# Two PSUM banks for the FFN outputs, two for the side work, a new order of its parts, and the bias of V added at eviction

## The chip, the cores and the metric

The kernel runs on one core of one Trainium2 chip. The metric is device time in microseconds (us), as the median of several runs; the profile is one execution of the same program, recorded by the hardware profiler. The engines are PE (TensorE, matmuls), DVE (VectorE), ACT (ScalarE), POOL (GpSimd, which here issues the indirect DMAs) and SP (SyncE, which issues the plain DMAs). Each runs its own instructions in the order in which they are written; between engines only semaphores order the work. PSUM, where PE writes, has eight banks.

## The reference

Four batches of 1024 tokens, 128 features, float32. A half-weighted FFN, an attention and a second half-weighted FFN follow each other, each on the normalised input and added to x:

```python
x = x + 0.5 * ffn(layernorm(x))
x = x + attn(layernorm(x))            # qkv = x @ W_qkv.T + b_qkv; causal softmax; attn @ v
x = x + 0.5 * ffn(layernorm(x))

def ffn(x):                            # the same weights both times
    topv, topi = top_k(x @ router, 2)  # of 8 experts
    gates = sigmoid(topv)
    for each chosen expert e:          # on rows scaled by the gate
        out += (silu(r @ w_in[e]) * (r @ w_swiglu[e])) @ w_out[e]
    out += (silu(x @ w_in_shared.T) * (x @ w_swiglu_shared.T)) @ w_out_shared.T
```

## The kernel before

A unit u is one batch in one of the two FFNs: u = 0 to 3 are the first FFN of the four batches, 4 to 7 the second. A unit has 8 shared tiles (s) and 23 slot tiles for the routed experts (r), each of 128 rows. The 248 tiles are numbered g and run in the order s0 s1 r0 r1 s2 | r2 s3 | r3 s4 | r4 s5 | r5 r6 r7 s6 s7. At each bar lies the attention of one batch (batch 0 at the first bar). The stretch from one bar to the next is called a stage here; the table of bars is `ATTN_AT` (tiles 70, 101, 132, 163).

**A tile's way.** Step i of the program has four slots. PE computes the two mid products of tile i (L806 to L808, three passes with high and low parts of the operands), ACT applies silu (L733), DVE multiplies (L1265; the product is named wide for shared tiles and hid for routed ones). A routed tile also needs its input rows turned (PE L959, ACT L755, DVE L1045, rowsT) and its hidden product turned (PE L964, ACT L753, hidT). Three steps later PE computes the tile's output y (L943, four matmuls) into bank 4. DVE adds a shared tile's y to x (L1273), ACT copies a routed tile's y to the buffer yb (L741). Since there is one bank, y of tile g waits until the y of tile g-1 has been read.

**Side work.** Between the slots of the steps a list `SIDES` spreads the other work. ROUTE of a unit normalises x (stats, newton, ln), turns it (PE transposes, ACT high, DVE low), computes the scores, picks the two experts, ranks the rows, computes the slot numbers (DVE L1230), scales the rows (DVE L1176, xg) and the owner of each slot tile. ATTN_IN does the same norm for the attention and computes q and k (PE, ACT L721, DVE L1237) and v (PE L876, ACT copy L725). COMBINE adds the routed outputs to x in four DVE additions (L1251). A part stands at a place in quarter steps, divided by the speed of its list entry: the tables `ROUTE_ONLY`, `ATTN_IN_ONLY`, `NORM_PARTS`. Side work has PSUM banks 5, 6 and 7.

**Attention.** For each of 8 query tiles: scores (L806 to L808, L990), DVE row maximum (L1285), ACT exponent (L772), turns (L999), the product with v (L1011) and DVE's update of x (L1295). The scores of the first query tiles are computed between the last three y of the stage.

**POOL.** scatter(u) issues 16 indirect DMAs (L602) that write the scaled rows to their slots; gather(u) issues 16 (L615) that fetch the routed outputs back, after the two stores of the unit's yb have landed. add_bias(b), L626, adds V's bias to x, which is the same as adding it to v since each row of the attention weights sums to one. COMBINE's additions 0 and 1 need the first eight DMAs of a gather, 2 and 3 all sixteen. The order on POOL is written by hand:

```python
gather(0); scatter(2); add_bias(0)
gather(1); scatter(3); add_bias(1)
gather(2); scatter(4); add_bias(2)
```

**SP** loads the slots' rows in chunks of four tiles (xs) and stores yb in two parts per unit, in order.

Of the kernel before, what the change touches and what calls it, by code (L numbers as in the profile page):

```python
# [30 lines left out]
T = S // P  # L31
SLOT_TILES = S * K // P + E - 1
FC = F // P
# [27 lines left out]
MID_BANK, TURN_BANK, Y_BANK, SIDE_BANK = 0, 2, 4, 5  # L61
# [17 lines left out]
NORM_PARTS = ([(t // 2, "stats", t) for t in range(T)] + [(4, "aggregate", 0), (5, "aggregate", 1)]  # L79
              + [(6, "variance", 0), (7, "halve", 0), (8, "seed", 0)]  # L80
              + [(9 + n, "newton", n) for n in range(9)] + [(18, "mean", 0)]
              + [(20 + 2 * t, "ln", t) for t in range(T)]
              + [(32 + 8 * h, "transpose", h) for h in range(2)] + [(35 + 8 * h, "high", h) for h in range(2)])
LOW_PARTS = [(38 + 8 * h, "low", h) for h in range(2)]
ROUTE_ONLY = [(42, "score", 0), (43, "score", 1), (50, "score", 2), (51, "score", 3), (54, "score_hi", 0),
              (55, "score_add", 0), (56, "top", 0), (57, "top", 1), (58, "top_at", 0), (59, "top_at", 1),
              (60, "expert", 0), (61, "onehot", 0), (62, "member", 0), (63, "prefix", 0), (63, "gate_fix", 0), (64, "gate_in", 0),
              (65, "gate_inv", 0), (68, "rank", 0), (66, "gate_silu", 0),
              (72, "count_up", 0), (73, "gate", 0), (74, "tiles", 0), (75, "tiles_f", 0), (76, "ends", 0),
              (77, "starts", 0), (78, "start_slots", 0), (79, "slot_rank", 0), (80, "picked", 0), (81, "slot_sum", 0),  # L90
              (82, "slots", 0), (83, "owner_cmp", 0), (84, "owner_sum", 0), (85, "owner", 0),
              (75, "scale", 0), (77, "scale", 1), (79, "scale", 2), (81, "scale", 3)]
ATTN_IN_ONLY = ([(45 + 5 * c, "qk", c) for c in range(4)] + [(48 + 5 * c, "qk_out", c) for c in range(4)]
                + [(49 + 5 * c, "qk_low", c) for c in range(4)]
                + [(64 + 2 * c, "v", c) for c in range(4)] + [(68 + 4 * c, "v_out", c) for c in range(2)])
PARTS = {ROUTE: sorted(NORM_PARTS + LOW_PARTS + ROUTE_ONLY, key=lambda p: p[0]),
         ATTN_IN: sorted(NORM_PARTS + ATTN_IN_ONLY, key=lambda p: p[0]),
# [49 lines left out]
def routed_next(u):  # L147
# [26 lines left out]
         (223, COMBINE, 5, 1, "whole"),  # L174
         (244, COMBINE, 6, 1, "whole"))


def program():
# [32 lines left out]

    moments = [p for p in NORM_PARTS if p[1] not in ("ln", "transpose", "high", "low")]
    turning = sorted((p for p in NORM_PARTS + LOW_PARTS if p[1] in ("ln", "transpose", "high", "low")), key=lambda p: p[0])
    chosen = [(at - 40, what, k) for at, what, k in ROUTE_ONLY]

# [48 lines left out]
def build(nc, x_d, wqkv_d, bqkv_d, router_d, win_sh_d, wout_sh_d, wsw_sh_d, win_d, wsw_d, wout_d, out_d):  # L264
# [5 lines left out]
    with ExitStack() as ctx:  # L270
# [117 lines left out]
        bias_added, bias_scaled = sem("bias_added"), sem("bias_scaled")  # L388
# [41 lines left out]
        ps_scores = ps[:, SIDE_BANK + 2, 0:T * 2 * E].rearrange("p (t w e) -> p t w e", w=2, e=E)  # L430
        ps_rank = ps[:, SIDE_BANK + 2, RANK_COL:RANK_COL + T * E]
        ps_count = ps[:, SIDE_BANK + 2, COUNT_COL:COUNT_COL + E]
        ps_y = ps[:, Y_BANK, 0:D]

        def qk_bank(c):
            return SIDE_BANK + (2, 0, 1, 2)[c]

        def v_bank(c):
            return SIDE_BANK + c
# [36 lines left out]
        def wait_side_bank(eng, user, k):  # L476

            kind, u = side_user_before(user)
            if kind == ROUTE:
                eng.wait_ge(lnT_lo_done, 2 * u + k + 1)  # L480
            elif kind == ATTN_IN:
                eng.wait_ge(v_done, 2 * u + k + 1)
            elif kind == ATTN:
                eng.wait_ge(o_done, T * (u + 1))

        def wait_last_side_bank(eng, user):

# [102 lines left out]
        def _(pool):  # L590
# [29 lines left out]
            def add_bias(b):  # L620

                pool.wait_ge(biases_in, 16 * 2)
                for done in (ln_even, ln_odd):
                    pool.wait_ge(done, T // 2 * (NORMS.index((ATTN_IN, b)) + 1))
                to = x[:, b * T:(b + 1) * T, :]
                nc.gpsimd.tensor_tensor(to, to, bias_v[:].unsqueeze(1).to_broadcast([P, T, D]), ALU.add  # L626
                                        ).then_inc(bias_added, 1)

# [35 lines left out]
            add_bias(3)  # L664
# [11 lines left out]
        def _(act):  # L676
# [13 lines left out]
            def norm_part(kind, u, what, k):  # L690
# [7 lines left out]
                if what == "high":  # L698
                    act.wait_ge(lnT_ps, 2 * n + k + 1)
                    if kind == ATTN_IN:  # L700
                        if u >= 1:
                            act.wait_ge(o_ps, T * u)
                        nc.scalar.copy(attT[:, half(k)], ps[:, SIDE_BANK + k, :]).then_inc(attT_done, 1)
                    else:
                        if u >= 2:
                            act.wait_ge(mid_ps, last_shared(u - 2) + 1)
                        nc.scalar.copy(lnT_of(u)[0][:, half(k)], ps[:, SIDE_BANK + k, :]).then_inc(lnT_hi_done, 1)
# [7 lines left out]
            def attn_in_part(b, what, k):  # L715
# [7 lines left out]
                if what == "v_out":  # L723
# [612 lines left out]
```

## Time and profile before

| | us |
|---|---|
| runs | 595.45, 596.47, 597.33 (median 596.47) |
| profiled execution | 596.27, of which span 594.5 |
| mean granted clock of PE | 0.966 |
| busy: PE | 516.3 (87%) |
| busy: DVE | 372.5 (63%) |
| busy: ACT | 346.2 (58%) |
| busy: POOL | 261.8 (44%) |

The span is what the profile shows; 1.77 us of the execution lie around it. PE's share is the highest, but a share is a mean over stages that have different limits. The granted clock is given as a share of full speed. "Idle before" is the time in which an engine had nothing to run ahead of an instruction, and the name behind it is what ended that time.

### The profile page before, as it was taken

The numbers are of one execution on the slowest core, as the hardware profiler recorded it, in microseconds if no ns is written. First come the engines' busy times: TensorE is split into PE (matmuls) and PEld (weight loads), VectorE is DVE, ScalarE is ACT, GpSimd is POOL, SyncE is SP. The second block draws the span as 40 slices with busy tenths as digits, with TensorE's granted clock in tenths as the row PEclk, the third lists the DMA queues.
The fourth block names the chain that finished last, engine by engine and source line by source line (L and its number), as shares of the span: only waits on it lengthen the run. The fifth ranks groups of instructions, "written<-read, shape, count | busy, mean of one in ns | idle before, by whom it ended". The sixth has DMA issues, their size and how long they took to land.

```text
span 594.5 us, 11833 instructions
## 1 busy us (share of the span) xinstructions
PE 516.3 (87%) x3441; PEld 448.7 (75%) x3441; DVE 372.5 (63%) x1479; ACT 346.2 (58%) x1040; POOL 261.8 (44%) x279
## 2 busy tenths in 40 slices
PE   3666897998998999798998798998898989989991
PEld 2655696887777878687888687887787979879991
DVE  4876958678545775756765647757548574435462
ACT  4142475765565776255785365783457768767620
POOL 2055450177877400577200676101774017767064
PEclk9989899999999999899999799999799999999996
DMA  7922122433421220412122312123212135374143
GB/s 231 323 83 72 50 81 77 117 84 104 129 54 52 79 67 2 115 54 67 46 66 49 83 54 66 33 67 90 55 54 67 33 99 152 106 214 114 36 132 88
DMA packets 76556, 52.68 MB, mean 89 GB/s; under 512 B 5968, under 2 KB 72400, under 8 KB 76496
## 3 DMA queue, kind: packets, MB, share of 16 engines
q1 hardware_dynamic: 68304, 35.14, 20.8%
q0 software_dynamic: 8192, 16.79, 9.5%
q8 instruction: 31, 0.51, 0.4%
q14 instruction: 29, 0.24, 0.1%
HBM read 26.35 MB, written 25.56 MB: 87 GB/s over the span
## 4 chain that ended last, share of the span: by engine, by line
PE 57%; DVE 17%; issue 7%; POOL 7%; DMA 5%; ACT 4%; SPq 0%; POOLq 0%; DVEq 0%; ACTq 0%
PE ps L943 13%; PE ps L806 8%; PE ps L808 7%; PE ps L807 7%; PE ps L964 5%; POOL gath L615 5%; PE ps L1011 4%; PE ps L999 3%; POOL slots L602 3%; PE ps L959 2%; PE ps L869 2%; DVE xg L1176 2%; DVE x L1251 2%; DVE stats L1069 2%; PE ps L832 2%
## 5 line engine op out<-in xcount | busy, mean ns | idle before, releaser
L615 POOL DMA_INDIRECT gath<-slot_out,slot x128 | 122.6, 958 | 191.4 <-issue 142.3
L602 POOL DMA_INDIRECT slots<-xg,slot x128 | 126.4, 987 | 111.4 <-DVE slot L1230 73.3
L733 ACT ACTIVATE silu<-ps 128x256 f32<-128x256 f32 x248 | 95.8, 386 | 99.9 <-PE ps L808 99.1
L943 PEld LDWEIGHTS ps<-weights_out,hidT 128*128 128x128 f32 x736 | 107.7, 191 | 20.7 <-issue 7.7
L943 PE MATMUL ps<-weights_out,hidT 128*128 x736 | 114.4, 278 | 2.0 <-ACT yb L741 0.8
L1265 DVE TENSOR_TENSOR hid<-silu,ps 128x256 f32<-128x256 f32 x184 | 76.7, 417 | 43.3 <-ACT silu L733 42.2
L806 PE MATMUL ps<-weights,rowsT_hi 128*128 x184 | 89.4, 486 | 11.6 <-DVE rowsT_lo L1045 11.4
L1045 DVE TENSOR_TENSOR rowsT_lo<-ps,rowsT_hi 128x128 fp32r<-128x128 f32 x184 | 53.1, 289 | 62.2 <-ACT rowsT_hi L755 60.1
L753 ACT COPY hidT<-ps 128x256 f32<-128x256 f32 x184 | 68.5, 372 | 26.6 <-PE ps L964 20.7
L964 PE MATMUL ps<-ident,hid 128*128 128x128 f32 x368 | 71.0, 275 | 3.1 <-DVE hid L1265 3.0
L807 PE MATMUL ps<-weights,rowsT_lo 128*128 x184 | 73.2, 398 | 0.0
L808 PE MATMUL ps<-weights,rowsT_hi 128*128 x184 | 73.0, 397 | 0.0
L943 PE MATMUL ps<-weights_out,wide 128*128 128x128 f32 x256 | 49.7, 325 | 15.8 <-DVE x L1273 15.8
L741 ACT ACTIVATE yb<-ps 128x128 f32<-128x128 f32 x184 | 51.1, 278 | 16.6 <-PE ps L943 9.8
L755 ACT CAST rowsT_hi<-ps 128x128 fp32r<-128x128 f32 x184 | 50.2, 273 | 15.1 <-PE ps L959 15.1
L943 PEld LDWEIGHTS ps<-weights_out,wide 128*128 128x128 f32 x256 | 40.5, 225 | 23.1 <-DVE x L1273 21.9
L959 PE MATMUL ps<-ident,xs 128*128 128x128 f32 x184 | 51.0, 277 | 5.6 <-DMA xs<-slots 5.6
L964 PEld LDWEIGHTS ps<-ident,hid 128*128 128x128 f32 x368 | 45.6, 141 | 9.3 <-DVE hid L1265 6.8
L806 PEld LDWEIGHTS ps<-weights,rowsT_hi 128*128 128x128 f32 x184 | 35.1, 191 | 19.1 <-issue 18.5
L1265 DVE TENSOR_TENSOR wide<-silu,ps 128x256 f32<-128x256 f32 x64 | 26.7, 417 | 28.3 <-ACT silu L733 19.2
L806 PE MATMUL ps<-lnT_hi,weights 128*128 128x256 f32 x128 | 43.6, 341 | 0.0
L808 PEld LDWEIGHTS ps<-weights,rowsT_hi 128*128 128x128 f32 x184 | 35.1, 191 | 8.2
(131 smaller groups left out, 968.1 us busy)
## 6 DMA issues: line engine op xcount, KB each, us to landing
xs<-slots SPq DMA_DIRECT2D x40, 256.0 KB
slot_out<-yb SPq DMA_DIRECT2D x8, 768.0 KB, 4.5
slot_out<-yb SPq DMA_DIRECT2D x8, 704.0 KB, 4.4
x<-in_L_attn_x SPq DMA_DIRECT2D x4, 512.0 KB, 6.6
slots<-yb SPq DMA_DIRECT2D x4, 512.0 KB, 6.6
slots<-xg,slot POOLq DMA_INDIRECT x128, 2.2
gath<-slot_out,slot POOLq DMA_INDIRECT x128, 2.5
out<-x SPq DMA_DIRECT2D x8, 256.0 KB, 3.4
```

Source lines behind the costliest of these rows:

```text
L602: nc.gpsimd.indirect_dma_start(out=slots_d[u % 2][:, :], out_offset=bass.IndirectOffsetOnAxis(ap=slots[u % 3][:, k, t:t + 1], axis=0), in_ ...
L615: nc.gpsimd.indirect_dma_start(out=gath[:, u % 2, t, k, :], out_offset=None, in_=y_d[u % 2][:, :], in_offset=bass.IndirectOffsetOnAxis(ap= ...
L733: nc.scalar.activation(silu[:, i % 2, :], ps[:, MID_BANK + i % 2, 0:F], ACT.Silu).then_inc(silu_done, 1)
L753: nc.scalar.copy(hidT[:, n % TURNED_BUFS, :], turn_bank(n, 0, F)).then_inc(hidT_done, 1)
L806: nc.tensor.matmul(out, w_hi, m_hi, start=start, stop=False)
L807: nc.tensor.matmul(out, w_lo, m_hi, start=False, stop=False)
L808: return nc.tensor.matmul(out, w_hi, m_lo, start=False, stop=stop)
L943: last = nc.tensor.matmul(ps_y, hidden_of(g, c), out_weights_of(g, c), start=c == 0, stop=c == FC - 1)
L959: last = nc.tensor.transpose(ps[:, TURN_BANK + n % 2, F:F + P], xs[q % XS_BUFS][:, j % CHUNK, :], ident[:])
L964: last = nc.tensor.transpose(ps[:, TURN_BANK + n % 2, c * P:(c + 1) * P], hid[:, hidden % 2, c * P:(c + 1) * P], ident[:])
L1045: return nc.vector.tensor_tensor(out, whole, high.bitcast(F32), ALU.subtract)
L1265: nc.vector.tensor_tensor(to, silu[:, i % 2, :], ps[:, MID_BANK + i % 2, F:2 * F], ALU.mult).then_inc(hid_done, 1)
```

## The change

Four things are edited.

1. The outputs y take banks 4 and 5 in turn (`y_bank`, `y_of`), the last two tiles of a run both bank 4. y of tile g now waits for the reading of tile g-2, or of g-1 where both have one bank.
2. Side work has banks 6 and 7. Waits go with it: the second transposes wait for the low part of the first half (or for attT), q and k's later pieces for the low part two pieces earlier, v for the low parts of q and k, and the next user's first transposes for both v evictions.
3. The two tables of parts are written out. The second transposes, their high and low parts stand 1.5 to 2 units later, the scores of the second half 2, and all that follows the rank stands 2 units earlier. ROUTE of unit 6 starts at 144.5 with speed 1.3 (before 142.5 and 1.1), COMBINE of unit 5 at 222.5 (before 223).
4. add_bias is gone from POOL. DVE evicts v from PSUM and adds the bias (two instructions per batch), in place of ACT's copy. On POOL scatter(3) stands ahead of gather(1).

```diff
-MID_BANK, TURN_BANK, Y_BANK, SIDE_BANK = 0, 2, 4, 5
+MID_BANK, TURN_BANK, Y_BANK, SIDE_BANK = 0, 2, 4, 6
...
-         (142.5, ROUTE, 6, 1.1, "whole"),
+         (144.5, ROUTE, 6, 1.3, "whole"),
...
+        def y_bank(g):
+
+            left = min(end for end in ATTN_AT + (len(TILES),) if end > g) - 1 - g
+            return Y_BANK + (left >= 2 and left % 2 == 0)
...
             scatter(2)
-            add_bias(0)
+            scatter(3)
             gather(1)
-            scatter(3)
-            add_bias(1)
             gather(2)
             scatter(4)
-            add_bias(2)
             gather(3)
...
-                if what == "v_out":
-                    act.wait_ge(v_ps, 2 * b + k + 1)
-                    nc.scalar.copy(v[:, 4 * k:4 * k + 4, :], ps[:, v_bank(k), :].rearrange("p (t d) -> p t d", d=D)
-                                   ).then_inc(v_done, 1)
...
-                    if k == 1:
-                        pe.wait_ge(attT_done, 2 * b + 1)
-                    if k == 3:
-                        pe.wait_ge(qk_lo_done, 4 * b + 1)
+                    if k >= 1:
+                        pe.wait_ge(attT_done, 2 * b + 2)
+                    if k >= 2:
+                        pe.wait_ge(qk_lo_done, 4 * b + k - 1)
...
-                        pe.wait_ge(qk_lo_done, 4 * b + 2 + c)
+                        pe.wait_ge(qk_lo_done, 4 * b + 3 + c)
...
-                    if g > 0:
-                        wait_y_read(pe, g - 1)
+                    if g > 1:
+                        wait_y_read(pe, g - 1 if y_bank(g) == y_bank(g - 1) else g - 2)
...
+                if what == "v_out":
+                    dve.wait_ge(biases_in, 16 * 2)
+                    dve.wait_ge(v_ps, 2 * b + k + 1)
+                    nc.vector.tensor_tensor(v[:, 4 * k:4 * k + 4, :], ps[:, v_bank(k), :].rearrange("p (t d) -> p t d", d=D),
+                                            bias_v[:].unsqueeze(1).to_broadcast([P, 4, D]), ALU.add).then_inc(v_done, 1)
...
-                    if q == 0:
-                        dve.wait_ge(bias_added, b + 1)
```

On POOL the part of the program from gather(0) on reads, before (L615 is a gather's DMA, L602 a scatter's, L626 add_bias):

```order
L615 DMA gath<-slot_out,slot 128x128 x16
L602 DMA slots<-xg,slot 2944x128 x16
L626 TENSOR_TENSOR x<-x,bias_v 128x1024
L615 DMA gath<-slot_out,slot 128x128 x16
L602 DMA slots<-xg,slot 2944x128 x16
L626 TENSOR_TENSOR x<-x,bias_v 128x1024
L615 DMA gath<-slot_out,slot 128x128 x16
```

and after (L647 gathers, L634 scatters):

```order
L647 DMA gath<-slot_out,slot 128x128 x16
L634 DMA slots<-xg,slot 2944x128 x32
L647 DMA gath<-slot_out,slot 128x128 x32
L634 DMA slots<-xg,slot 2944x128 x16
L647 DMA gath<-slot_out,slot 128x128 x16
```

Thirty-two scatter DMAs now stand between gather(0) and gather(1), where 16 and one add_bias stood; gather(2) follows gather(1) at once.

On DVE the last shared tiles of the first stage after a bar (s3, just ahead of the attention of batch 1) read before (L1265 is the product wide, L1273 the addition of y, L1285 the first row maxima of the attention, the others parts of ROUTE):

```order
L1176 TENSOR_TENSOR xg<-ln,gate 128x512
L1265 TENSOR_TENSOR wide<-silu,ps 128x256
L1230 CAST slot<-slot_f 128x16
L1273 SCALAR_TENSOR_TENSOR x<-ps,x 128x128
L1194 TENSOR_TENSOR owner_cmp<-tiles_end,iota_j 1x184
L1199 TENSOR_REDUCE owner_f<-owner_cmp 1x23
L1204 TENSOR_SCALAR owner<-owner_f 1x23
L1265 TENSOR_TENSOR wide<-silu,ps 128x256
L1273 SCALAR_TENSOR_TENSOR x<-ps,x 128x128 x2
L1285 TENSOR_REDUCE nbias<-ps 128x1
```

and after (L1193 xg, L1287 wide, L1247 slot, L1295 the addition of y, L1307 the row maxima):

```order
L1193 TENSOR_TENSOR xg<-ln,gate 128x512
L1247 CAST slot<-slot_f 128x16
L1211 TENSOR_TENSOR owner_cmp<-tiles_end,iota_j 1x184
L1287 TENSOR_TENSOR wide<-silu,ps 128x256
L1216 TENSOR_REDUCE owner_f<-owner_cmp 1x23
L1295 SCALAR_TENSOR_TENSOR x<-ps,x 128x128
L1221 TENSOR_SCALAR owner<-owner_f 1x23
L1287 TENSOR_TENSOR wide<-silu,ps 128x256
L1295 SCALAR_TENSOR_TENSOR x<-ps,x 128x128 x2
L1307 TENSOR_REDUCE nbias<-ps 128x1
```

The parts of ROUTE have moved ahead by two or three places among the products; all of them still stand in front of the last wide. PE's order in the same place is unchanged.

On PE the stretch's last y and first scores read, after, with the semaphores that each waits for (L960 is y, L822 to L824 are products or scores):

```order
L960 MATMUL ps<-weights_out,wide 128x128 [waits shared_added]
L960 MATMUL ps<-weights_out,wide 128x128
L960 MATMUL ps<-weights_out,wide 128x128 [waits shared_added]
L960 MATMUL ps<-weights_out,wide 128x128
L822 MATMUL ps<-qkT_hi 128x256 [waits qk_lo_done,hid_done]
L823 MATMUL ps<-qkT_hi,qkT_lo 128x256
L824 MATMUL ps<-qkT_lo,qkT_hi 128x256
L1007 MATMUL ps<-before,masked 128x128
L960 MATMUL ps<-weights_out,wide 128x128 [waits shared_added,hid_done]
```

The rows are the same as before; what differs is the number that shared_added has to reach, one addition less than before at the first two of these y. The first scores wait for the last product (hid_done), before as after.

## Rows read from the trace of the kernel before

**Rows 1.** The page, chain that ended last: share of the span by engine.

```profile
PE 57%; DVE 17%; issue 7%; POOL 7%; DMA 5%; ACT 4%; SPq 0%; POOLq 0%; DVEq 0%; ACTq 0%
```

**Rows 2.** What PE waited for: us in total, times, longest us.

```profile
PE ps L943 <- DVE x L1273: 16.4, 20, 1.4
...
PE ps L943 <- ACT yb L741: 0.8, 1, 0.8
```

**Rows 3.** Timeline of PE, end of s3: start, us, instruction [idle before <-releaser].

```profile
244.87 0.71 PE L943 MATMUL ps<-weights_out,wide 128*128 128x128 f32 x4 [1.24 <-DVE x L1273]
...
247.65 1.22 PE L943 MATMUL ps<-weights_out,wide 128*128 128x128 f32 x4 [1.37 <-DVE x L1273]
249.26 1.22 PE L943 MATMUL ps<-weights_out,wide 128*128 128x128 f32 x4 [0.38 <-DVE x L1273]
250.13 0.56 PE L806 MATMUL ps<-qkT_hi 128*128 128x256 f32 x1
...
254.40 0.45 PE L806 MATMUL ps<-qkT_hi 128*128 128x384 f32 x1 [0.38 <-DVE x L1273]
```

**Rows 4.** Timeline of DVE in the same stretch.

```profile
240.30 0.42 DVE L1265 TENSOR_TENSOR wide<-silu,ps 128x256 f32<-128x256 f32 x1 [0.78 <-PE ps L943]
...
248.33 0.41 DVE L1265 TENSOR_TENSOR wide<-silu,ps 128x256 f32<-128x256 f32 x1
248.91 0.29 DVE L1273 SCALAR_TENSOR_TENSOR x<-ps,x 128x128 f32<-128x128 f32 x1 [0.16 <-PE ps L943]
```

**Rows 5.** Busy time in windows, granted clock (PEclk), DMA share, GB/s.

```profile
59.30:62.70 3.40, 3.40 (x15) 2.84 (x14) 3.30 (x12) 1.03 (x3) 0.00 (x0) 0.50 0.01 2
247.00:250.00 3.00, 1.97 (x7) 1.67 (x8) 1.97 (x8) 1.01 (x1) 2.39 (x3) 0.50 0.24 60
250.00:254.00 4.00, 4.00 (x20) 3.57 (x18) 1.30 (x4) 1.22 (x5) 3.08 (x4) 0.52 0.19 52
```

**Rows 6.** Timeline of POOL, gather(0) to the end of gather(1).

```profile
115.57 0.98 POOL L615 DMA_INDIRECT gath<-slot_out,slot  x1 [30.71 <-DMA slot_out<-yb]
...
135.63 1.03 POOL L602 DMA_INDIRECT slots<-xg,slot  x1 [0.30 <-issue]
...
156.01 2.39 POOL L626 TENSOR_TENSOR x<-x,bias_v 128x1024 f32<-128x1024 f32 x1
158.56 0.99 POOL L615 DMA_INDIRECT gath<-slot_out,slot  x1 [0.16 <-issue]
...
177.38 0.95 POOL L615 DMA_INDIRECT gath<-slot_out,slot  x1 [0.31 <-issue]
```

**Rows 7.** Timeline of DVE at COMBINE of unit 1, additions 1 to 3.

```profile
191.22 0.68 DVE L1251 TENSOR_TENSOR x<-x,gath 128x512 f32<-128x512 f32 x1
...
192.02 0.68 DVE L1251 TENSOR_TENSOR x<-x,gath 128x512 f32<-128x512 f32 x1
192.62 0.41 DVE L1265 TENSOR_TENSOR hid<-silu,ps 128x256 f32<-128x256 f32 x1
```

**Rows 8.** DMA issues from 105 to 205: count, KB each, median us to landing.

```profile
gath<-slot_out,slot POOLq DMA_INDIRECT x32, 2.5
```

**Rows 9.** Timeline of PE at the first routed tiles (r0).

```profile
58.50 0.33 PE L959 MATMUL ps<-ident,xs 128*128 128x128 f32 x1 [2.72 <-DMA xs<-slots]
...
64.58 0.71 PE L943 MATMUL ps<-weights_out,wide 128*128 128x128 f32 x4 [0.88 <-DVE x L1273]
...
69.32 0.71 PE L943 MATMUL ps<-weights_out,hidT 128*128 x4 [0.61 <-DVE x L1273]
```

**Rows 10.** Timeline of DVE ahead of scatter(0).

```profile
33.18 0.35 DVE L1105 TENSOR_SCALAR ln<-x,mv,rstd 128x128 f32<-128x128 f32 x1
```

**Rows 11.** Groups by line on DVE: busy, mean ns | idle before.

```profile
L1237 DVE SCALAR_TENSOR_TENSOR qkT_lo<-ps,bias_qk,qkT_hi 128x512 fp32r<-128x512 f32 x16 | 12.0, 749 | 2.2 <-ACT qkT_hi L721 1.9
...
L1045 DVE TENSOR_TENSOR lnT_lo<-ps,lnT_hi 128x512 fp32r<-128x512 f32 x16 | 10.9, 683 | 2.5 <-ACT lnT_hi L707 2.5
```

**Rows 12.** The same for ACT.

```profile
L725 ACT COPY v<-ps 128x512 f32<-128x512 f32 x8 | 4.7, 583 | 1.1 <-PE ps L876 1.1
```

More of the change, by code:

```diff
@@ L75 @@
 WIDE_BUFS = 6
[L79 to L97, printed above, removed]
+ROUTE_PARTS = [
+    (0, "stats", 0), (0, "stats", 1), (0, "stats", 2), (1, "stats", 3), (2, "stats", 4), (2, "stats", 5),
+    (3, "stats", 6), (3, "stats", 7), (4, "aggregate", 0), (5, "aggregate", 1), (6, "variance", 0),
+    (7, "halve", 0), (8, "seed", 0), (9, "newton", 0), (10, "newton", 1), (11, "newton", 2),
+    (12, "newton", 3), (13, "newton", 4), (14, "newton", 5), (15, "newton", 6), (16, "newton", 7),
+    (17, "newton", 8), (18, "mean", 0), (20, "ln", 0), (22, "ln", 1), (24, "ln", 2), (26, "ln", 3),
+    (28, "ln", 4), (30, "ln", 5), (32, "ln", 6), (32, "transpose", 0), (34, "ln", 7), (35, "high", 0),
+    (38, "low", 0), (42, "transpose", 1), (42, "score", 0), (43, "score", 1), (44.5, "high", 1),
+    (48, "low", 1), (52.5, "score", 2), (53, "score", 3), (54, "score_hi", 0), (55, "score_add", 0),
+    (56, "top", 0), (57, "top", 1), (58, "top_at", 0), (59, "top_at", 1), (60, "expert", 0),
+    (61, "onehot", 0), (62, "member", 0), (63, "prefix", 0), (63, "gate_fix", 0), (64, "gate_in", 0),
+    (64, "gate_silu", 0), (65, "gate_inv", 0), (68, "rank", 0), (70, "count_up", 0), (71, "gate", 0),
+    (72, "tiles", 0), (73, "tiles_f", 0), (73, "scale", 0), (74, "ends", 0), (75, "starts", 0),
+    (75, "scale", 1), (76, "start_slots", 0), (77, "slot_rank", 0), (77, "scale", 2), (78, "picked", 0),
+    (79, "slot_sum", 0), (79, "scale", 3), (80, "slots", 0), (81, "owner_cmp", 0), (82, "owner_sum", 0),
+    (83, "owner", 0)]
@@ L98 @@
+PARTS = {ROUTE: sorted(ROUTE_PARTS, key=lambda p: p[0]),
+         ATTN_IN: sorted(ATTN_IN_PARTS, key=lambda p: p[0]),
          COMBINE: [(2 * n, "add", n) for n in range(4)],
@@ L170, with p_chosen @@
          (134, ATTN_IN, 3, 1.2, "whole"),
-         (142.5, ROUTE, 6, 1.1, "whole"),
+         (144.5, ROUTE, 6, 1.3, "whole"),
          (163, COMBINE, 4, 1, "whole"),
          (165, ROUTE, 7, 1, "whole"),
-         (223, COMBINE, 5, 1, "whole"),
+         (222.5, COMBINE, 5, 1, "whole"),
          (244, COMBINE, 6, 1, "whole"))
+def p_chosen(what):
+    return what not in ("stats", "aggregate", "variance", "halve", "seed", "newton", "mean", "ln", "transpose", "high", "low")
 def program():
@@ L210, in side @@
         return start, speed, kind, u, PARTS[kind] if parts is None else parts
-    moments = [p for p in NORM_PARTS if p[1] not in ("ln", "transpose", "high", "low")]
-    turning = sorted((p for p in NORM_PARTS + LOW_PARTS if p[1] in ("ln", "transpose", "high", "low")), key=lambda p: p[0])
-    chosen = [(at - 40, what, k) for at, what, k in ROUTE_ONLY]
+    into = ("ln", "transpose", "high", "low")
+    ordered = PARTS[ROUTE]
+    turning = [p for p in ordered if p[1] in into]
+    moments = [p for p in ordered if p[1] in ("stats", "aggregate", "variance", "halve", "seed", "newton", "mean")]
+    chosen = [(at - 40, what, k) for at, what, k in ordered if p_chosen(what)]
     out.append((SETUP,))
@@ L702, in norm_part @@
                             act.wait_ge(o_ps, T * u)
-                        nc.scalar.copy(attT[:, half(k)], ps[:, SIDE_BANK + k, :]).then_inc(attT_done, 1)
+                        nc.scalar.copy(attT[:, half(k)], ps[:, SIDE_BANK, :]).then_inc(attT_done, 1)
                     else:
@@ L974, in attn @@
                     pe.wait_ge(hidT_done, len([g for g in range(end) if TILES[g][1] == EXPERT]))
-                    for k in range(2):
-                        wait_side_bank(pe, (ATTN, b), k)
+                    wait_y_read(pe, end - 3)
+                    wait_side_bank(pe, (ATTN, b), 0)
                     wait_last_side_bank(pe, (ATTN, b))
@@ L1109, in norm_part @@
                     dve.wait_ge(lnT_hi_done, 2 * u + k + 1)
[L1110 removed]
+                    low(lo[:, half(k)], ps[:, turned_bank(kind, u, k), :], hi[:, half(k)]).then_inc(lnT_lo_done, 1)
             def route_part(u, what, k):
```

63 lines of the change are left out of this document (38 added, 25 removed).

## The prediction

> **What bounds the kernel now.** I read the page's chain first. More than half of it is PE, and DVE and POOL have 17% and 7% [rows 1]. So PE sets most of the time, and what remains to be gained are the moments in which PE waits. The view of waits says how much of that belongs to the bank of y: 20 waits for DVE's addition of a shared tile, 16.4 us in all, and one wait of 0.8 us for ACT's copy of a routed tile [rows 2]. A second bank for y therefore has nothing to give in the 184 routed tiles. It can only help beside shared tiles.
>
> The timeline of PE then says where those 20 are. Three of them, 1.24, 1.37 and 0.38 us, lie at the end of s3, just ahead of the first scores at 250.13 [rows 3], and the same three stand at the ends of s4 and s5: 3 x 2.99 = 9.0 us. Three more lie where r0 begins, the first of 0.88 and the last of 0.61, 2.1 us together [rows 9]. The remaining 5.3 us lie before scatter(0) has ended or beside the last gather, where POOL decides and PE has time to spare.
>
> The windows show the second cost of this place: from 247 to 254 the granted clock is 0.50 to 0.52, which is the 1.2 GHz level, and one y takes 1.22 us in place of 0.71 [rows 3, 5]. DVE's timeline shows what else binds there. A gap of 0.78 us is at 240.30, and soon behind it DVE goes from one instruction to the next until the last wide product, 248.33 to 248.74 [rows 4]. The last y and the first scores cannot come before that product.
>
> Last I read POOL. From gather(0) at 115.57 to the end of gather(1) it issues without a pause [rows 6]. That stretch is the one that the change orders anew.
>
> **The change, part by part.** All durations are of the profiled execution, 596.27 us, which is 0.20 below the median.
>
> *scatter(3) ahead of gather(1), add_bias gone.* A gather takes POOL 135.63 - 115.57 = 20.06 us, a scatter 156.01 - 135.63 = 20.38 [rows 6]. After the change gather(1) begins at 115.57 + 20.06 + 2 x 20.38 = 176.39 instead of 158.56. Its sixteenth DMA is issued 177.38 - 158.56 = 18.82 later, at 195.21, the issue takes 0.95, and it lands 2.5 us after that [rows 6, 8]: 198.7. COMBINE's third addition needs all sixteen, and before it ran at 192.02 [rows 7]. That is 6.6 us too late. Behind the waiting addition on DVE stands the hid product of the stage's second routed tile [rows 7]. PE needs it for the turn of that tile and soon stands still. The removed add_bias is in this sum already (its 2.55 us would come on top).
>
> What comes off is what moves gather(0) itself. It waits for the second store of r0, so each gain in front of that store shifts all of this chain. One ln part of 0.35 us no longer stands in front of the slots on which scatter(0) waits [rows 10]. Of the 2.1 us of waits at the start of r0 about half should go, 1.05, since DVE is nearly full there (3.30 of 3.40 us [rows 5]). Together 1.4; bounds 0.35 and 2.5. So the second stage starts 6.6 - 1.4 = 5.2 us late, bounds 4.1 and 6.3. Whatever else is gained between 115 and 190, the first attention included, is swallowed by this wait, as POOL's issue alone sets its end.
>
> The clock after such a stop: at 58.50 PE had waited 2.72 us, and in the next 3.40 us the clock is 0.50 [rows 5, 9]. If that repeats, it costs between nothing (another engine is the bound there) and 1.7 us (half of 3.40). I take 1.0, as routed tiles are bound by PE.
>
> *Two banks for y.* At the ends of s3, s4 and s5 the last product still ends at 248.74 or a little earlier, as all parts of ROUTE still stand in front of it on DVE. But the two y that PE issues behind it now (y of the third and second last tile wait for nothing) are no longer late, and the scores can follow at 248.75 rather than 250.13: 1.38 us. The most is all waits there, 1.24 + 1.37 + 0.38 and the 0.38 before the third scores: 3.37 [rows 3]; it would need the full clock too. The least is nothing, if DVE is later by what PE gains. I take 2.0, nearer to the row of DVE, three times: 6.0 us. In routed tiles nothing is gained.
>
> *Two banks for side work.* The new waits are for low parts. Beside routed tiles the second transposes stand two units later than before, behind the low part that frees their bank, and I cost them at nothing; the cover is the part order itself. If it fails, PE waits with the next mid products queued behind it, up to the length of a low part, 0.68, or a qk one, 0.75 [rows 11], at six places of a stage (two second transposes, two pieces of q and k, two of v): up to 4.3 us a stage. I hold that end for the range's upper side.
>
> *V's bias on DVE.* Eight additions of 128x512 from PSUM. The nearest rows are 683 and 749 ns [rows 11], so 5.5 to 6.0 us of DVE in all, 1.5 per batch, against 8 x 583 ns freed on ACT [rows 12]. In batches 1 to 3 they fall among routed tiles, where DVE has free time; cost nothing, or 4.5 us if the cover were gone. In batch 0 the stop above hides them.
>
> *ROUTE 6 and COMBINE 5.* No row prices this; half a step either way is about 1 us. I take zero.
>
> Sum: 596.27 + 5.2 + 1.0 - 6.0 = 596.5, and 0.2 for the median: 596.7. No change, as the loss at one place and the gain at three others cancel.
>
> **The rivals.**
>
> *A. The clock comes back too (faster).* If PE's waits at the stage ends go wholly, there is no stretch at 0.50 and each stage gives 3.2 rather than 2.0. For it: the half clock follows the two longest waits of the stage [rows 3, 5]. Against it: DVE fills the stretch, so PE must still wait for products somewhere. With 2.0 in place of 1.4 in front of gather(0): 596.3 + 4.6 + 1.0 - 9.6 = 592.3.
>
> *B. gather(1) is not missed (faster).* PE's queue might hold enough work while DVE waits, or the additions could turn out to have time. Against it: hid stands right behind the addition [rows 7]. Then the first attention's gain counts as well: 596.3 - 1.4 - 4 x 2.0 = 586.9.
>
> *C. Late gather paid in full, banks idle (slower).* DVE is the bound at the stage ends: the products set the scores, wide for wide, and the second bank only moves PE's idle time from in front of y to in front of the next mid products. The half clock stays. Then g is 0 to 1 per stage, and with 6.3 + 1.0 at gather(1) the time is 596.3 + 7.3 - 1.5 = 602.1. It decides from a gain of less than 1.4 us per stage on (602.5 less three times that is 598.3). For it: DVE's row without a gap up to 248.74 [rows 4]. The Trainium skill's "TensorE: Matmul & The Clock Gate" (section "HAM oscillation — how this bites in real kernels") reports a kernel in which double buffering in PSUM gave no further gain once its loop kept PE fed; by that rule this would be the case here, with nothing from the banks, 596.3 + 5.2 + 1.0 = 602.5. No run here shows that yet; the trace of before has only one bank for y.
>
> **How the numbers follow.** A measurement of this kernel can tell 0.3%, 1.8 us. The forecast has 0.35, A 0.27, C 0.26, B 0.12. The forecast's own range is 594 to 599. The parts of the range: A and the forecast are inside, C up to 602; B alone is left out below, and the worst of C above. So 589.5 to 602.5. Faster: A, B and a little of the forecast, 0.40; slower: C and a little, 0.28; the same 0.32.
>
> **What would show it.** On DVE the third COMBINE addition of unit 1 should wait for the gather by some 5 to 6 us, at about 197, and PE should stand still then, with a lower clock behind it; if the addition comes without a wait, B holds. The y waits on DVE's addition should fall from 16.4 to under 8 us. The distance from one attention to the next should shrink by about 2 us; by 3 and without half clock, A; by less than 1, C. DVE's additions for v should take 0.68 to 0.75 us and nobody should wait for them. If PE waits for low parts at transposes or qk pieces, my cover was wrong.

## The result and the profile after

The changed kernel takes 593.15 us (median of 7 runs, 592.50 to 595.10) against 596.47 before: a ratio of 0.9955, interval 0.9938 to 0.9971. It is 3.3 us faster by the medians, 2.7 by the ratio. No change had been forecast, with 596.7 and 594 to 599 as the forecast's own range; rival A had stood at 592.3.

The profiled execution took 593.21 us, span 591.5. The chain of its page still has PE as the largest share, with DVE and POOL less than before ([rows 1]; it names 69% of the span in all):

```profile
PE 45%; DVE 9%; issue 7%; POOL 4%; ACT 2%; DMA 2%; POOLq 0%; DVEq 0%; ACTq 0%
```

What PE waited for, as in [rows 2] (us in total, times, longest; L960 is y, L870 the rank, L981 the turn of hid, L822 a product or score, L976 the turn of a routed tile's rows):

```profile
PE ps L870 <- DVE so_far L1174: 12.0, 6, 4.5
...
PE ps L981 <- DVE hid L1287: 8.2, 6, 5.2
...
PE ps L822 <- DVE wide L1287: 5.7, 5, 1.6
PE ps L976 <- DMA xs<-slots: 5.1, 2, 3.0
PE ps L960 <- DVE x L1295: 2.5, 3, 1.1
```

The waits of y have gone from 16.4 us to 2.5. Two waits are new: 5.2 us for one hid product and 5.7 us for the product wide. The wait for so_far, which the rank reads, has grown from 9.1 us to 12.0, as one of 2.3 us has come ahead of r0, where y waits stood.

DVE at COMBINE of unit 1, additions 1 to 3, which answers to [rows 7]:

```profile
190.65 0.70 DVE L1273 TENSOR_TENSOR x<-x,gath 128x512 f32<-128x512 f32 x1
...
196.90 0.69 DVE L1273 TENSOR_TENSOR x<-x,gath 128x512 f32<-128x512 f32 x1 [5.35 <-DMA gath<-slot_out,slot]
197.51 0.41 DVE L1287 TENSOR_TENSOR hid<-silu,ps 128x256 f32<-128x256 f32 x1
```

POOL at the same place, as in [rows 6], and the instruction of PE that stood behind the wait:

```profile
114.55 0.98 POOL L647 DMA_INDIRECT gath<-slot_out,slot  x1 [31.24 <-DMA slot_out<-yb]
...
175.38 0.97 POOL L647 DMA_INDIRECT gath<-slot_out,slot  x1 [0.30 <-issue]
...
194.37 0.94 POOL L647 DMA_INDIRECT gath<-slot_out,slot  x1 [0.30 <-issue]
```

```profile
197.97 0.69 PE L981 MATMUL ps<-ident,hid 128*128 128x128 f32 x2 [5.21 <-DVE hid L1287]
```

gather(1) starts at 175.4 instead of 158.6, its last DMA is issued at 194.4, the third addition runs at 196.9 instead of 192.0, and PE stands still for 5.2 us. That is the stop that was forecast.

PE at the end of s3, as in [rows 3], from the rank to the first scores:

```profile
245.56 0.20 PE L870 MATMUL ps<-member,not_before 128*128 128x64 bf16 x1 [1.54 <-DVE so_far L1174]
...
252.11 0.39 PE L822 MATMUL ps<-lnT_hi,weights 128*128 128x256 f32 x1 [1.60 <-DVE wide L1287]
...
254.60 0.71 PE L960 MATMUL ps<-weights_out,wide 128*128 128x128 f32 x4 [1.08 <-DVE x L1295]
255.07 0.36 PE L822 MATMUL ps<-qkT_hi 128*128 128x256 f32 x1
```

Where three y waits of 1.24, 1.37 and 0.38 us stood, there is one wait of 1.60 us for the product and one of 1.08 us for y; the wait of 0.38 us ahead of the third scores is still there. In sum PE's waits have hardly fallen, from 3.4 us to 3.1. One y takes 0.71 us, at the full clock. The windows (columns as in [rows 5], the granted clock is the third from last) after the stop, at the three stage ends and behind the wait for the rows of r7:

```profile
198.00:204.00 6.00, 5.80 (x20) 4.84 (x21) 4.92 (x27) 2.12 (x7) 0.00 (x0) 0.50 0.01 1
247.00:254.00 7.00, 4.92 (x41) 4.54 (x39) 6.62 (x24) 2.05 (x6) 1.91 (x2) 1.00 0.71 187
...
332.00:339.00 7.00, 4.31 (x29) 3.93 (x29) 6.12 (x23) 2.35 (x4) 3.30 (x4) 0.88 0.52 130
417.00:424.00 7.00, 5.48 (x41) 4.74 (x41) 5.93 (x21) 2.92 (x7) 4.21 (x5) 1.00 0.38 109
532.00:537.00 5.00, 4.96 (x34) 4.58 (x35) 2.05 (x6) 3.61 (x12) 3.78 (x5) 1.00 0.22 58
```

Behind the stop PE runs at 1.2 GHz; at the stage ends, where the same windows had 0.51, 0.53 and 0.55 before, it now runs at 2.4 GHz but for a part of one (3.4 us, at the end of s4). Another stretch of 3.4 us lies in r3, from 282.6 on.

Each kernel was profiled a second time later (e13, e14 below). The table gives both executions of each, cut at the same instructions (last scores of an attention, turn of the rows of a routed unit's last tile, first scores of the next attention), in us:

| stretch | before, twice | after, twice | mean difference |
|---|---|---|---|
| start to last scores of the first attention | 181.3, 180.9 | 180.8, 180.1 | -0.65 |
| to the end of r2 (holds the stop) | 47.6, 47.6 | 55.2, 54.1 | +7.05 |
| end of s3 and its attention | 37.7, 37.0 | 34.1, 35.6 | -2.5 |
| r3 | 47.6, 47.6 | 48.8, 48.2 | +0.9 |
| end of s4 and its attention | 37.8, 37.6 | 35.4, 34.1 | -2.95 |
| r4 | 47.6, 47.6 | 46.4, 46.4 | -1.2 |
| end of s5 and its attention | 37.7, 37.7 | 35.9, 35.9 | -1.8 |
| r5, r6 | 79.5, 79.9 | 79.8, 79.9 | +0.15 |
| r7 | 39.3, 38.7 | 36.6, 36.8 | -2.3 |
| rest | 38.3, 38.3 | 38.4, 38.4 | +0.1 |

What the clock costs in such a stretch, and what is gained at the same clock, can be read from the end of s3 with its attention: the changed kernel, first and second execution, and the kernel before, second execution.

```profile
235.97:270.10 34.13, 29.38 (x222) 26.33 (x221) 22.32 (x89) 16.79 (x46) 14.05 (x15) 1.00 0.24 64
234.25:269.80 35.55, 30.81 (x222) 27.74 (x222) 22.29 (x89) 16.89 (x46) 15.20 (x16) 0.95 0.25 64
228.58:265.52 36.94, 31.62 (x223) 27.99 (x222) 22.19 (x89) 17.15 (x46) 17.58 (x19) 0.95 0.24 65
```

With 3.4 us of half clock in it the changed kernel's stretch is 1.4 us longer than without. At the same clock, 0.95, the changed kernel takes 1.4 us less than the kernel before.

### The profile page after: what moved, and what is told of

Read it like the earlier page. It is cut to its first block, busy times and chain, and to the rows that moved or that the text cites. A ratio compares the mean times of both kernels' runs of the same rounds, so it can differ in the third digit from the quotient of the medians.

```text
span 591.5 us, 11837 instructions
## 1 busy us (share of the span) xinstructions
PE 510.8 (86%) x3441; PEld 446.7 (76%) x3441; DVE 378.4 (64%) x1487; ACT 340.2 (58%) x1032; POOL 252.4 (43%) x275
## 4 chain that ended last, share of the span: by engine, by line
PE 45%; DVE 9%; issue 7%; POOL 4%; ACT 2%; DMA 2%; POOLq 0%; DVEq 0%; ACTq 0%
PE ps L960 10%; PE ps L822 7%; PE ps L823 6%; PE ps L824 6%; POOL gath L647 4%; PE ps L981 4%; PE ps L1028 3%; PE ps L1016 2%; PE ps L976 2%; PE ps L886 2%; DVE x L1273 1%; PE ps L849 1%; DVE xg L1193 1%; PE ps L893 1%; DVE top_at L1149 1%
## 5 line engine op out<-in xcount | busy, mean ns | idle before, releaser
L647 POOL DMA_INDIRECT gath<-slot_out,slot x128 | 123.8, 967 | 229.0 <-issue 197.5
L634 POOL DMA_INDIRECT slots<-xg,slot x128 | 125.3, 979 | 103.6 <-DVE slot L1247 65.5
L960 PEld LDWEIGHTS ps<-weights_out,hidT 128*128 128x128 f32 x736 | 109.1, 193 | 18.5 <-issue 5.4
L960 PE MATMUL ps<-weights_out,hidT 128*128 x736 | 114.4, 279 | 1.3 <-issue 0.9
L1287 DVE TENSOR_TENSOR hid<-silu,ps 128x256 f32<-128x256 f32 x184 | 76.8, 418 | 39.2 <-ACT silu L749 35.8
L822 PE MATMUL ps<-weights,rowsT_hi 128*128 x184 | 90.1, 490 | 11.2 <-DVE rowsT_lo L1062 11.0
L981 PE MATMUL ps<-ident,hid 128*128 128x128 f32 x368 | 71.7, 277 | 8.3 <-DVE hid L1287 8.2
L824 PE MATMUL ps<-weights,rowsT_hi 128*128 x184 | 73.2, 398 | 0.0
L981 PEld LDWEIGHTS ps<-ident,hid 128*128 128x128 f32 x368 | 45.9, 142 | 14.8 <-DVE hid L1287 13.0
L976 PE MATMUL ps<-ident,xs 128*128 128x128 f32 x184 | 51.3, 279 | 5.2 <-DMA xs<-slots 5.1
L822 PEld LDWEIGHTS ps<-weights,rowsT_hi 128*128 128x128 f32 x184 | 35.5, 193 | 18.9 <-issue 18.0
L822 PE MATMUL ps<-lnT_hi,weights 128*128 128x256 f32 x128 | 44.8, 350 | 5.7 <-DVE wide L1287 5.7
L960 PE MATMUL ps<-weights_out,wide 128*128 128x128 f32 x256 | 42.3, 291 | 2.7 <-DVE x L1295 2.5
L824 PEld LDWEIGHTS ps<-weights,rowsT_hi 128*128 128x128 f32 x184 | 35.1, 191 | 8.3
L1287 DVE TENSOR_TENSOR wide<-silu,ps 128x256 f32<-128x256 f32 x64 | 26.7, 417 | 21.9 <-ACT silu L749 11.4
L960 PEld LDWEIGHTS ps<-weights_out,wide 128*128 128x128 f32 x256 | 36.8, 204 | 4.5 <-DVE x L1295 3.3
```

The lines of the kernel that those rows point to most:

```text
L634: nc.gpsimd.indirect_dma_start(out=slots_d[u % 2][:, :], out_offset=bass.IndirectOffsetOnAxis(ap=slots[u % 3][:, k, t:t + 1], axis=0), in_ ...
L647: nc.gpsimd.indirect_dma_start(out=gath[:, u % 2, t, k, :], out_offset=None, in_=y_d[u % 2][:, :], in_offset=bass.IndirectOffsetOnAxis(ap= ...
L822: nc.tensor.matmul(out, w_hi, m_hi, start=start, stop=False)
L824: return nc.tensor.matmul(out, w_hi, m_lo, start=False, stop=stop)
L960: last = nc.tensor.matmul(y_of(g), hidden_of(g, c), out_weights_of(g, c), start=c == 0, stop=c == FC - 1)
L976: last = nc.tensor.transpose(ps[:, TURN_BANK + n % 2, F:F + P], xs[q % XS_BUFS][:, j % CHUNK, :], ident[:])
```

## The experiments

The theory: the new order on POOL costs some 7 us, two y banks give some 6, and what remains is in parts that the forecast had put at nothing. The rival: the clock, not the waits, makes the difference. The kernel before was measured again beside each group of runs, with medians from 595.67 to 596.47; a difference of under 1 us between runs of different groups says nothing.

**e1, gather(1) back ahead of scatter(3), in the changed kernel.**

```diff
-            scatter(3)
             gather(1)
+            scatter(3)
             gather(2)
```

> The changed kernel with gather(1) back ahead of scatter(3); nothing else differs. Theory 1 (the new order on POOL is a loss that the rest of the change has to earn back): DVE's wait of 5.35 us for the gather goes, and with it the half clock behind it; between the end of the first attention (0.57 us earlier than before the change) and the end of r2 (7.0 later) 7.6 us were lost, so about 7 us come back: 593.2 - 7.3 = 586, from 584.5 to 587.5. Theory 2 (the place of the half clock decides): with the stages moved back to where they stood before the change, the half clock comes back at the stage ends, three times some 1.5 us, and only 3 us remain: 589 to 591.

Measured: 585.46 us, ratio to the kernel before 0.9832, 0.9812 to 0.9852. 7.7 us less than the changed kernel. gather(1) begins at 157.47, with its unit's stores, and the third addition waits for nothing (DVE's timeline):

```profile
190.12 0.68 DVE L1273 TENSOR_TENSOR x<-x,gath 128x512 f32<-128x512 f32 x1
190.93 0.68 DVE L1273 TENSOR_TENSOR x<-x,gath 128x512 f32<-128x512 f32 x1
```

Theory 1 is confirmed: the new order on POOL is a plain loss. By the stretches of the table, r2 takes 48.0 us in e1, and 55.2 and 54.1 in the changed kernel. It costs more than the 5.35 us of the wait, since the half clock comes behind it and the first attention's gain is swallowed.

**e2, all y in bank 4, in the changed kernel.**

```diff
-            return Y_BANK + (left >= 2 and left % 2 == 0)
+            return Y_BANK
...
-                    if g > 1:
+                    if g > 0:
```

> The changed kernel with all outputs y in bank 4 (bank 5 stays unused beside them); side work, part order, POOL and the bias as in the changed kernel. Theory 1 (the second bank makes the gain at the stage ends): PE's waits for DVE's addition come back from 2.5 to some 12 to 16 us, three stage ends lose about 2 us each: 593.2 + 6 = 599, from 597 to 601. Rival (the new part order makes the gain, the products on DVE are the bound): under 595.5, and the waits for y only take the place of the waits for the product wide (5.7 us).

Measured: 599.32, 6.2 us more than the changed kernel. PE's waits for y are back:

```profile
PE ps L960 <- DVE x L1295: 18.5, 22, 1.7
```

So the second bank gives some 6 us, where 6.0 were forecast: 6.2 by the medians, with ten runs of e2 from 595.58 to 601.47. The rival (products as the bound, the bank gives nothing) falls. The clock is not the whole of it: at the end of s4 with its attention neither the profile of e2 nor the second one of the changed kernel (e14) has half clock.

```profile
322.25:357.77 35.52, 30.39 (x222) 26.66 (x222) 22.41 (x89) 16.86 (x46) 15.08 (x16) 1.00 0.24 64
318.04:352.17 34.13, 29.39 (x223) 26.32 (x222) 22.30 (x89) 16.79 (x46) 14.01 (x15) 1.00 0.25 64
```

The bank alone gives 1.4 us there, and at the end of s5, again without half clock, 1.9 us (37.8 and 35.9). At the end of s3 e2 takes 37.9 us, with 6.8 us of half clock. Rival C had applied to this kernel what the Trainium skill's "TensorE: Matmul & The Clock Gate" (section "HAM oscillation — how this bites in real kernels") reports of another: that double buffering in PSUM gave no further gain. Here it gives one, as PE was not fed at these places: with one bank it waits 18.5 us for y.

**e3, the old tables of parts and the old starts of ROUTE 6 and COMBINE 5, in the changed kernel.** The diff is the third edit of the change, undone.

> The changed kernel with the old tables of parts, ROUTE of unit 6 at 142.5 with speed 1.1 and COMBINE of unit 5 at 223; banks, POOL order and the bias as in the changed kernel. Theory 1 (the parts' order is worth the 2.4 us in r7 and little else): ROUTE 7's slots come about 0.7 us later, PE's wait for the rows of r7 is 2.9 us again with half clock behind it: 593.2 + 2.4, and up to 1.5 more for waits on two side banks: 595 to 597.5. Rival (the order also frees DVE at the stage ends): 598 or more. If it is within 1 us of 593.2 the order gives nothing.

Measured: 604.23, 11.1 us more (four runs, 601.39 to 607.33). That is above theory 1's 597.5 and in the rival's range, which has no upper end; but the larger part is another cause than the rival's. PE's waits show it (L841 is the transposes of the side work, L973 the turn of hid; a low part lies on L1054):

```profile
PE ps L973 <- DVE hid L1279: 9.4, 6, 6.4
...
PE ps L841 <- DVE lnT_lo L1054: 7.0, 7, 1.2
```

Two side banks with the old places make PE wait seven times for a low part. In the changed kernel the transposes wait 0.5 us in all.

**e4, V's bias on POOL and v copied by ACT as before, with gather(1) first; to compare with e1.** The diff is the fourth edit undone, without the new POOL order.

> Like the kernel with gather(1) ahead of scatter(3), but V's bias added by POOL to x and v copied by ACT, as before the change. Theory 1 (the bias is hidden on either engine): the same as that kernel within 1 us, 585 to 587. Rival a (DVE's 5.5 us of evictions lie on the path at the stage ends): up to 2 us faster than it. Rival b (ACT's copies lie ahead of the exponent at four attentions): 1 to 2 us slower.

Measured: 588.18, 2.7 us more than e1: the time is rival b's and larger, but not at four attentions. PE's wait for the exponent is 2.9 us, 5 times, one of them 0.9; in e1 it is 2.0, 4 times (rows of the waits, e4 and e1):

```profile
PE ps L1033 <- ACT prob L805: 2.9, 5, 0.9
```

```profile
PE ps L1016 <- ACT prob L788: 2.0, 4, 0.5
```

The waits differ at one attention only, the first; up to its last scores e4 takes 181.5 us and e1 180.3. The rest of the loss lies mostly at the ends of s3 and s4, where e4's profile has 10.2 us of half clock and e1's 3.4.

**e9, the same edit alone, in the kernel before.**

> The kernel before with V evicted and its bias added by DVE, and add_bias gone from POOL; nothing else differs. Theory 1 (ACT's two copies stood ahead of the table load and the first exponent of the first attention: 1.25 us there, the rest of the 2.7 us by the clock at stage ends): 1.3 us faster, 593.5 to 595. Theory 2 (the move is worth 2.7 us by itself): 592 to 593.5. What was forecast (hidden on either engine): 595.2 to 596.2.

Measured: 594.82 beside 596.34, ratio 0.997, 0.995 to 0.999: 1.5 us, theory 1. Of this 0.9 us stands at the first attention: ACT's table load (1.28 us, at 166.03 in the kernel before) no longer waits behind two copies of v; it is at 163.47 in e9 and at 163.31 in the changed kernel, and PE's wait for the exponent falls from 2.9 us to 2.0. What was forecast, nothing, is outside the interval.

**e5, the new tables and starts alone, in the kernel before.**

> The kernel before with the new tables of parts, ROUTE of unit 6 at 144.5 with speed 1.3 and COMBINE of unit 5 at 222.5; three side banks, one y bank, the old POOL order and bias. Theory 1 (the new places only cover the waits that two side banks bring, and are worth nothing without them): within 1.2 us of the kernel before, 594.5 to 597. Theory 2 (the parts behind the rank, two units earlier, also free DVE at the stage ends and start scatter(7) earlier): 2 to 4 us faster, 591.5 to 594.

Measured: 593.91 beside 596.34, ratio 0.9962, 0.9929 to 0.9996. The median says theory 2, 2.4 us, but its ten runs go from 589.75 to 597.63, and the profiled one was among the slowest. It is faster; how much is not well known.

**e6, the transposes, their high and low parts and the late scores at their old places, with gather(1) first** (the table of ROUTE is shown; in ATTN_IN the transposes and high parts go back likewise)**.**

```diff
-    (38, "low", 0), (42, "transpose", 1), (42, "score", 0), (43, "score", 1), (44.5, "high", 1),
-    (48, "low", 1), (52.5, "score", 2), (53, "score", 3),
+    (38, "low", 0), (40, "transpose", 1), (42, "score", 0), (43, "score", 1), (43, "high", 1),
+    (46, "low", 1), (50, "score", 2), (51, "score", 3),
```

> The kernel with gather(1) ahead of scatter(3), with the transposes, their high and low parts and the scores of the second half at their old places; the parts behind the rank stay two units earlier. Theory 1 (these places are the cover for two side banks): PE waits for the low parts again, 0.5 to 7 us in all, and six stretches of routed tiles lose 1 to 1.5 us each: 585.5 + 6 to 9 = 591.5 to 594.5. Rival (the parts behind the rank carry the 11 us of the old tables): under 588.

Measured: 592.83, 7.4 us more than e1 (6.4 by the ratios to before); theory 1. The seven waits are back:

```profile
PE ps L846 <- DVE lnT_lo L1059: 7.1, 7, 1.2
```

**e7, the parts behind the rank two units later, where they were, with gather(1) first.** In the tables count_up 70 becomes 72, and so on to owner, 83 to 85.

> The kernel with gather(1) ahead of scatter(3), with all parts behind the rank two units later, where they were; the transposes and the starts of ROUTE 6 and COMBINE 5 as changed. Theory 1 (they fill DVE at the ends of s3, s4 and s5 ahead of the last products): 0.7 to 1.3 us per stage, 587.5 to 589.5. Rival (DVE does the same work ahead of the last product either way): 585 to 586.3.

Measured: 590.68 (five runs, 588.07 to 592.08), 5.2 us more than e1 by the medians and 4.1 by the ratios to before; theory 1 had 2 to 4. Its waits beside those of e1 (4.1 for the rows, 2.6 for y, 5.4 for wide):

```profile
PE ps L973 <- DMA xs<-slots: 6.1, 2, 3.3
...
PE ps L957 <- DVE x L1292: 4.6, 5, 1.7
PE ps L819 <- DVE wide L1284: 2.3, 4, 0.8
```

The place is not theory 1's: the end of s3 takes 35.5 us in both profiles, as the wait for wide falls by nearly as much as the wait for y grows. e7 loses 1.3 us up to the last scores of the first attention (the wait of 3.3 us is the one for the first rows of r0), 2.0 at the end of s4, with 3.4 us of half clock that e1 lacks there, and 1.9 in r7. There scatter(7) begins 0.9 us later behind the last attention than in e1, the wait for the rows is 2.86 us instead of 2.44, and half clock follows it. Each of the two groups of new places thus earns its part: one covers the two banks, the other starts the scatters earlier. That it keeps DVE free at the stage ends is not shown.

**e8, ROUTE 6 and COMBINE 5 at their old starts, with gather(1) first.**

```diff
-         (144.5, ROUTE, 6, 1.3, "whole"),
+         (142.5, ROUTE, 6, 1.1, "whole"),
...
-         (222.5, COMBINE, 5, 1, "whole"),
+         (223, COMBINE, 5, 1, "whole"),
```

> The kernel with gather(1) ahead of scatter(3), with ROUTE of unit 6 back at 142.5 and speed 1.1 and COMBINE of unit 5 back at 223; all tables of parts as changed. Theory 1 (these two starts carry the 2.4 us that the changed kernel gained in r7): 587 to 589, PE's wait for the rows of r7 near 2.9 us. Rival (what was forecast, nothing): 584.5 to 586.5.

Measured: 586.30, ratio to before 0.9845 where e1 has 0.9832, and the intervals overlap. The rival: nothing, as forecast.

**e10, the rank's matmuls 1.5 units later, with gather(1) first** (68 becomes 69.5 in ROUTE).

> The kernel with gather(1) ahead of scatter(3), with the rank's matmuls 1.5 units later in ROUTE, so that the next products stand ahead of them on PE. Theory 1 (DVE is the bound at the stage ends): PE's wait for so_far, 1.5 us a stage, goes, but the wait for the product wide grows by the same: 584.5 to 586.5. Rival (PE's blocked queue is the bound): 1 us a stage, 581.5 to 583.

Measured: 585.43, the same as e1, as theory 1 has it. PE's wait went from 12.0 to 4.1 us at the rank, but grew by less at the product, from 5.4 to 8.9:

```profile
PE ps L822 <- DVE wide L1287: 8.9, 10, 1.7
...
PE ps L870 <- DVE so_far L1174: 4.1, 2, 2.3
```

The profiled execution did gain: 1.6 us up to the last scores of the first attention, and some 0.5 at the ends of s3 and s4 each, with the same half clock as in e1. It lost 1.3 us in r7, with half clock that e1 has not.

**e11, the store of batch 0 behind the last loads of r7's rows, with gather(1) first.**

```diff
-                store_slots(u)
-                if u == LAST - 1:
+                if u == LAST:
                     store_out(0)
+                store_slots(u)
```

> The kernel with gather(1) ahead of scatter(3), with the store of batch 0's result issued behind the last loads of unit 7's rows, not ahead of them. Theory 1 (PE's wait for the rows of r7, 2.1 to 2.9 us with up to 3.4 us of half clock behind it, is a load that stands behind 0.5 MB of stores on the DMA engines, and POOL's gather beside it sets how long): the wait falls under 1 us, 582 to 584. Rival (the load waits for the second store of r6 itself): the wait stays, 585 to 586.

Measured: 586.52 (584.32 to 588.01), not told apart from e1, so the time of theory 1 did not come. The wait itself fell as theory 1 has it, from 2.44 us in e1 to

```profile
524.78 0.33 PE L976 MATMUL ps<-ident,xs 128*128 128x128 f32 x1 [0.35 <-DMA xs<-slots]
```

and r7 took 34.9 us in place of 37.0. The profiled execution lost as much before that: 2.3 us at the ends of s4 and s5, with half clock that e1's did not have, and 0.7 each ahead of the first attention's last scores and in r3, less 1.4 that it gained at the end of s3.

**e12, e10 and e11 together.**

> The kernel with gather(1) ahead of scatter(3), and both further edits: the rank 1.5 units later, the store of batch 0 behind the last loads. If the waits that these two took away (some 4 us of PE's waits, and 2.1 us at r7) are on the path, 581 to 583.5; if the clock's place or other waits take them back, 584.5 to 586.

Measured over five rounds: 583.31, in the first of the two ranges; ratio to before 0.9792, 0.9766 to 0.9818. This version beats both kernels, by 13 and 10 us; the interval of the ratio overlaps that of e1, so that the last two edits add something is likely, not shown.

**e13 and e14, both kernels unchanged, profiled again.**

> The kernel before, unchanged, profiled a second time. Theory 1 (where the half clock falls changes from one execution to the next): the half clock is not at the same stage ends and not of the same length as in the first profile, and the difference of the two times (up to 4 us) is found there, while PE's waits agree within 1 us. Theory 2 (it belongs to the kernel): the same three stretches of some 6.8 us at 247, 332 and 418 again, and the time within 0.7 us of 596.3.

> The changed kernel, unchanged, profiled a second time. Theory 1: DVE's wait of 5.35 us for the gather and PE's wait behind it come again within 0.5 us, and a half clock behind them, but the half clock at the later stage ends lies elsewhere than at 282 and 337. Theory 2: all stretches again at the same places.

Measured: before 594.95, after 591.30. The windows of the second execution of before, at the three stage ends and behind r7's wait:

```profile
247.00:254.00 7.00, 5.73 (x30) 5.01 (x31) 3.06 (x11) 1.87 (x6) 5.18 (x6) 0.76 0.20 53
332.00:339.00 7.00, 6.23 (x28) 5.47 (x28) 2.75 (x10) 1.46 (x6) 5.17 (x7) 0.59 0.19 48
...
532.00:536.00 4.00, 4.00 (x18) 3.53 (x16) 1.00 (x3) 1.74 (x6) 2.91 (x4) 0.57 0.19 49
```

and of after, behind the stop, at two stage ends and behind r7's wait:

```profile
195.00:202.00 7.00, 5.02 (x17) 4.07 (x18) 5.76 (x28) 1.74 (x6) 0.00 (x0) 0.51 0.02 5
251.00:257.00 6.00, 4.92 (x28) 4.43 (x27) 3.71 (x13) 2.40 (x6) 4.50 (x5) 0.72 0.17 44
332.00:339.00 7.00, 4.31 (x34) 3.76 (x34) 6.22 (x22) 2.51 (x5) 4.01 (x4) 1.00 0.44 118
...
530.00:535.00 5.00, 4.86 (x34) 4.47 (x35) 1.95 (x6) 3.54 (x12) 3.78 (x5) 1.00 0.22 58
```

Neither theory is whole. The stop comes again: the third addition waits 4.82 us for the gather in e14 and PE 4.69 us behind it. That the kernel before runs its stage ends at half clock is its own: all three, both times. How long the stretch is changes: 0.51 and 0.76 at the same place. In the changed kernel one such stretch is left at a stage end, at another stage each time.

## Why the prediction was wrong

No change was forecast, 3.3 us were gained, and the time is below the forecast's own range. By place, the table has +6.4 us at the stop (forecast 6.2), -7.25 at the three stage ends (forecast -6.0), -2.3 in r7, for which the sum had no term, and next to nothing elsewhere. By the steps:

- **scatter(3) ahead of gather(1): right.** Forecast: the third addition near 197 with a wait of 5 to 6 us, PE standing still, half clock behind, 5.2 + 1.0 = 6.2 us. Measured: 196.9, 5.35 us, 0.50, and up to the end of r2 the table gives 7.05 - 0.65 = 6.4. Rival B is out. The parts fit less well than the sum: the addition came 4.9 and 4.1 us late in the two executions, and 2.1 and 1.6 us were lost from there to the end of r2, with 6.2 and 5.1 us of half clock behind PE's stop where 3.4 had been reckoned. So some luck is in the 6.4, as the one part came out smaller and the other larger. Its whole price, with the gain that it swallows, is 7.7 us (e1).
- **Two banks for y: right in mechanism; the term was too small by the clock.** 6.0 forecast, 6.2 measured (e2). At the same clock the bank gives 1.4 us at the end of s4 and 1.9 at the end of s5: near what the earlier scores were worth in the forecast, 1.38, and less than the 2.0 taken. What makes it 7.25 at the three stage ends together is the half clock that leaves as well: rival A's term, though PE's waits did not go as rival A wanted. That DVE's product becomes the next wait, 1.60 us, is also as argued; it takes back less than rival C needed.
- **Two banks for side work: right, with its cover.** PE waits 0.5 us for low parts at the transposes and 0.5 us once for a low part of q and k ahead of v; with the old places the transposes wait 7.0 and 7.1 us (e3, e6). The end held for a failed cover, up to 4.3 us per stage, was too high: the loss of e6 is 7.4 us in all.
- **V's bias on DVE: half of the argument was missing.** It was put at nothing, since DVE's time is hidden. DVE's side was right (683 ns each, hidden). But ACT's side was left out: its copies stood ahead of the table load and the first exponent. Alone it is worth 1.5 us (e9), with gather(1) first 2.7 (e4 against e1), of which about 1 us is the wait at the first attention and the rest falls on stretches with another clock. In the changed kernel the part at the first attention is swallowed by the stop; that this edit has a share in the 3.3 us is not shown.
- **The new places behind the rank: the step that failed.** The prediction only asked whether they stand ahead of the last product, and gave them nothing else. Putting them back costs 4 to 5 us with gather(1) first (e7), 1.9 of it in r7 by the profile; together with the other new places they gain in the kernel before too (e5). The starts of ROUTE 6 and COMBINE 5, put at zero, are at zero (e8).
- **r7 was not in the sum.** 2.3 us of the gain lie there. PE waits there for a load behind 0.5 MB of stores (e11 takes the wait away), 2.91 and 2.31 us before, 2.09 and 2.36 after; the larger part is the half clock that follows it in both profiles of before and in neither of after. Half clock is worth 1.7 us there: e10 takes 38.2 us with it behind a wait of 2.17, the changed kernel 36.6 without it behind one of 2.09. With the old places behind the rank it follows in all five profiles (before twice, e3, e7, e9; waits of 2.3 to 2.9 us), with the new ones in four of nine (1.7 to 2.6 us). Why it follows in the one and not in the other stays open: e1 has none after 2.44 us, e10 has one after 2.17.

So the stop and the gain from the banks nearly cancelled as worked out; what the forecast lacked were the earlier parts behind the rank with r7, which had no term, and the clock at the stage ends, which it had left to rival A. Taken one at a time the parts don't add up to the whole, since the stop swallows what is gained ahead of it.

## What to carry to other kernels

An engine that issues DMAs by itself is a queue: before swapping two groups on it, add up what stands ahead of the one that somebody waits for. Here 16 indirect DMAs were 20 us, and moving one group cost 7.7 us of a change that without it gives some 10. An edit that moves work from one engine to another has two sides: look at what stood behind it on the engine that it leaves, not only at whether the new one has time. When banks are taken from one user for another, the places of the parts that use them have to move with it: the same banks lost 7 us with the transposes and what hangs on them at the old places, and 11 with all parts there.

## What the runs showed of the hardware

One program's runs spread by more than the edits under test: ten runs of e5 lie between 589.75 and 597.63 us. Two profiles of the kernel before differ by 1.7 us in span with nearly the same waits for y (16.4 and 17.2 us in all), and the granted clock over the same stage end was 0.51 and 0.76. The length of a single wait does not tell whether half clock follows: none came behind waits of 2.36 and 2.44 us for the rows of r7, and some did behind 2.17 and 2.31. At the end of s3, 3.4 us of it made the changed kernel's stretch 1.4 us longer. A single profile of such a kernel therefore tells which wait is there, but not what it costs to a microsecond.
